# A two-layer graph network on one core: fewer table rows per piece in layer 0, two loads waited for later, layer norm by halves

### What does this kernel compute?

```python
dst = jnp.minimum((3125 * jax.random.uniform(key, (100000,)) ** 2.0).astype(jnp.int32), 99999)   # then sorted
def layer0(x, bond, pairs, kernel, bias):
    edge_mats = (bond @ kernel + bias).reshape(e, d, d)             # (100000, 32, 32)
    transformed = einsum('eij,ej->ei', edge_mats, x[pairs[:, 1]])   # pairs[:, 1] is dst
    return segment_sum(transformed, pairs[:, 0], num_segments=n)    # pairs[:, 0] is src
def layer1(y, ex, W1, b1, W2, b2, src, dst):
    m = relu(concatenate([y[src], ex], axis=1) @ W1.T + b1)
    s, cnt = segment_sum(m, dst, n), segment_sum(1, dst, n)
    return relu(where(cnt > 0, s / maximum(cnt, 1), 0) @ W2.T + b2)
x = layernorm(x + layer0(x, ...));  x = layernorm(x + layer1(x, ...))
```

### Which lines change?

- Layer 0: a piece takes 192 rows on 96 partitions in place of 256 on 128. The broadcast of `near` goes to 96 partitions, and VectorE's product works on 96 partitions. Partitions 96 to 127 of `product` and `table_rows` are cleared once, and `spread_close` is zero there. The run-time test `is_close` now asks for pieces of at most 11 nodes (192 // 17) where it asked for 15.
- The buffer `bonds` is filled by one write of ones on VectorE, where GpSimd wrote zeros and then one row of ones.
- Preparation: `node_iota` and `node_feats` are loaded last, and waited for at the end of the message stage. The early bond split (load, both halves, stores) is wholly on GpSimd and its queue.
- Layer norm of both layers goes by halves of the node tiles, with the transposes, the copies and the store of a half behind it. The second half of the node sums in the target stage has its own PSUM bank.
- Hidden stage: two buffers are cleared by VectorE in place of GpSimd.

```diff
@@ -46 +46 @@
-CLOSE_ROWS = CLOSE_CHUNKS * 128
+CLOSE_PARTS = 96
+CLOSE_ROWS = CLOSE_CHUNKS * CLOSE_PARTS
...
@@ -137 +138 @@
+    nodes_loaded = sem("nodes_loaded")
...
@@ -217 +219 @@
-        nodes_loaded = sem("nodes_loaded")
...
@@ -243 +244 @@
+                sp.dma_start(starts[:, :], span_starts.partition_broadcast(PREP)).then_inc(rows_loaded, 16)
...
-                sp.dma_start(starts[:, :], span_starts.partition_broadcast(PREP)).then_inc(rows_loaded, 16)
...
@@ -261 +262 @@
-                sp.wait_ge(early_split, 2)
-                sp.dma_start(by_segment(bond_parts_dram[0:BOND, 0:EARLY]), early_high[:, :].bitcast(F32)).then_inc(early_stored, 16)
-                sp.dma_start(by_segment(bond_parts_dram[BOND:, 0:EARLY]), early_low[:, :].bitcast(F32)).then_inc(early_stored, 16)
-                sp.dma_start(node_iota[:, :], node_row.partition_broadcast(EDGE_TILE)).then_inc(nodes_loaded, 16)
-                sp.dma_start(node_feats[:, :, :], x_nodes).then_inc(nodes_loaded, 16)
...
-                sp.wait_ge(early_stored, 32)
...
-                sp.wait_ge(nodes_loaded, 32)
+                sp.dma_start(node_iota[:, :], node_row.partition_broadcast(EDGE_TILE)).then_inc(nodes_loaded, 16)
+                sp.dma_start(node_feats[:, :, :], x_nodes).then_inc(nodes_loaded, 16)
...
+                pool.dma_start(early_whole[:, :], by_segment(bond_rows[:, 0:EARLY])).then_inc(early_loaded, 16)
...
+                pool.wait_ge(early_loaded, 16)
+                nc.gpsimd.tensor_copy(early_high[:, :], early_whole[:, :]).then_inc(early_split, 1)
...
+                pool.wait_ge(early_split, 2)
+                pool.dma_start(by_segment(bond_parts_dram[0:BOND, 0:EARLY]), early_high[:, :].bitcast(F32)).then_inc(early_stored, 16)
+                pool.dma_start(by_segment(bond_parts_dram[BOND:, 0:EARLY]), early_low[:, :].bitcast(F32)).then_inc(early_stored, 16)
+                pool.wait_ge(early_stored, 32)
...
@@ -300 +303 @@
-                act.dma_start(early_whole[:, :], by_segment(bond_rows[:, 0:EARLY])).then_inc(early_loaded, 16)
-                act.wait_ge(early_loaded, 16)
-                nc.scalar.activation(early_high[:, :], early_whole[:, :], ACT.Copy).then_inc(early_split, 1)
...
@@ -460 +460 @@
+            sp.wait_ge(nodes_loaded, 32)
...
@@ -495 +496 @@
+            dve.wait_ge(nodes_loaded, 32)
...
@@ -728 +730 @@
-        near = sb(ctx, name("near"), [128, TABLE_SLOTS, SUPER], U8)
+        near = sb(ctx, name("near"), [CLOSE_PARTS, TABLE_SLOTS, SUPER], U8)
...
@@ -736 +738 @@
+        product_cleared = sem(name("product_cleared"))
+        table_cleared = sem(name("table_cleared"))
...
@@ -772 +776 @@
-                engine.dma_start(table_rows[:, slot, w, :, :], edge_table[bass.ds(row, CLOSE_ROWS), :].rearrange("(p c) d -> p c d", c=CLOSE_CHUNKS)
+                engine.dma_start(table_rows[0:CLOSE_PARTS, slot, w, :, :], edge_table[bass.ds(row, CLOSE_ROWS), :].rearrange("(p c) d -> p c d", c=CLOSE_CHUNKS)
...
@@ -783 +787 @@
-                    sp.wait_ge(ones_set, 2)
+                    sp.wait_ge(ones_set, 1)
...
-                sp.dma_start(near[:, pair * 2:pair * 2 + 2, :], near_table[0:1, bass.ds(start, 2 * SUPER)].partition_broadcast(128)
+                sp.dma_start(near[:, pair * 2:pair * 2 + 2, :], near_table[0:1, bass.ds(start, 2 * SUPER)].partition_broadcast(CLOSE_PARTS)
...
@@ -800 +804 @@
+            sp.wait_ge(nodes_loaded, 32)
...
+            nc.vector.memset(bonds[:, :, :, :].bitcast(F32), 1.0).then_inc(ones_set, 1)
+            nc.vector.memset(product[CLOSE_PARTS:128, :, :, :], 0.0).then_inc(product_cleared, 1)
+
...
-                    nc.vector.scalar_tensor_tensor(out=by_group(product[:, slot % 2, c, :]), in0=by_group(near[:, slot, :]), scalar=close_node[:, c:c + 1],
-                                                   in1=spread_ps[:, SUPER_GROUPS * c:SUPER_GROUPS * (c + 1), 0:GROUP],
+                    nc.vector.scalar_tensor_tensor(out=by_group(product[0:CLOSE_PARTS, slot % 2, c, :]), in0=by_group(near[:, slot, :]), scalar=close_node[0:CLOSE_PARTS, c:c + 1],
+                                                   in1=spread_ps[0:CLOSE_PARTS, SUPER_GROUPS * c:SUPER_GROUPS * (c + 1), 0:GROUP],
...
@@ -882 +890 @@
+                        if c == 0 and first_use(s - 1):
+                            pe.wait_ge(product_cleared, 1)
+                            pe.wait_ge(table_cleared, 1)
...
-            pe.wait_ge(ones_set, 2)
+            pe.wait_ge(ones_set, 1)
...
@@ -897 +908 @@
-            nc.gpsimd.memset(bonds[:, :, :, :].bitcast(F32), 0.0).then_inc(ones_set, 1)
-            pool.wait_ge(ones_set, 1)
-            nc.gpsimd.memset(bonds[SPLIT * BOND:SPLIT * BOND + 1, :, :, :].bitcast(F32), 1.0).then_inc(ones_set, 1)
-
...
@@ -923 +930 @@
-            pool.wait_ge(ones_set, 2)
+            nc.gpsimd.memset(table_rows[CLOSE_PARTS:128, :, :, :, :], 0.0).then_inc(table_cleared, 1)
+            pool.wait_ge(table_cleared, 1)
...
@@ -968 +976 @@
-    def normalize(dve, step, layer, value, square, stat, root, variance_done, root_done):
+    def normalize(dve, step, part, at, value, square, stat, root, variance_done, root_done):
...
-        wide = lambda a: a.unsqueeze(2).to_broadcast([128, NODE_TILES, D])
-        step(v.tensor_reduce(stat[:, :], value[:, :, :], AX.X, ALU.add))
-        step(v.tensor_scalar(stat[:, :], stat[:, :], 1.0 / D, None, ALU.mult))
-        step(v.tensor_tensor(value[:, :, :], value[:, :, :], wide(stat[:, :]), ALU.subtract))
-        step(v.tensor_tensor(square[:, :, :], value[:, :, :], value[:, :, :], ALU.mult))
-        step(v.tensor_reduce(stat[:, :], square[:, :, :], AX.X, ALU.add))
-        step(v.tensor_scalar(stat[:, :], stat[:, :], 1.0 / D, EPS, ALU.mult, ALU.add))
+        n = at.stop - at.start
+        wide = lambda a: a.unsqueeze(2).to_broadcast([128, n, D])
+        step(v.tensor_reduce(stat[:, at], value[:, at, :], AX.X, ALU.add))
+        step(v.tensor_scalar(stat[:, at], stat[:, at], 1.0 / D, None, ALU.mult))
+        step(v.tensor_tensor(value[:, at, :], value[:, at, :], wide(stat[:, at]), ALU.subtract))
+        step(v.tensor_tensor(square[:, at, :], value[:, at, :], value[:, at, :], ALU.mult))
+        step(v.tensor_reduce(stat[:, at], square[:, at, :], AX.X, ALU.add))
+        step(v.tensor_scalar(stat[:, at], stat[:, at], 1.0 / D, EPS, ALU.mult, ALU.add))
...
-        dve.wait_ge(root_done, 1)
-        step(v.reciprocal(root[:, :], root[:, :]))
-        step(v.tensor_tensor(node_feats[:, 0:NODE_TILES, :], value[:, :, :], wide(root[:, :]), ALU.mult))
+        dve.wait_ge(root_done, part + 1)
+        step(v.reciprocal(root[:, at], root[:, at]))
+        step(v.tensor_tensor(node_feats[:, at, :], value[:, at, :], wide(root[:, at]), ALU.mult))
...
@@ -1154 +1163 @@
+        node_parts = [slice(b * BANK_TILES, min((b + 1) * BANK_TILES, NODE_TILES)) for b in range(2)]
+        EARLY_BANKS = BANK_TILES // HIDDEN_TILES
+
...
@@ -1169 +1181 @@
-                act.wait_ge(variance_done, 1)
-                nc.scalar.activation(root[:, :], stat[:, :], ACT.Sqrt).then_inc(root_done, 1)
-                for b in range(2):
+                def copy_nodes(b):
...
+
+                def take_root(b):
+                    act.wait_ge(variance_done, b + 1)
+                    nc.scalar.activation(root[:, node_parts[b]], stat[:, node_parts[b]], ACT.Sqrt).then_inc(root_done, 1)
+
+                take_root(0)
+                copy_nodes(0)
+                take_root(1)
...
+                    if b == EARLY_BANKS:
+                        copy_nodes(1)
...
@@ -1206 +1226 @@
-                pe.wait_ge(nodes_normal, 1)
-                for b in range(2):
+                def turn_nodes(b):
+                    pe.wait_ge(nodes_normal, b + 1)
...
+
+                turn_nodes(0)
...
+                    if b == EARLY_BANKS:
+                        turn_nodes(1)
...
@@ -1237 +1261 @@
-                    at = slice(b * BANK_TILES, min((b + 1) * BANK_TILES, NODE_TILES))
+                    at = node_parts[b]
...
-                normalize(dve, step, 0, value, square, stat, root, variance_done, root_done)
-                v.sem_inc(nodes_normal, 1)
+                    normalize(dve, step, b, at, value, square, stat, root, variance_done, root_done)
+                    v.sem_inc(nodes_normal, 1)
...
@@ -1349 +1373 @@
-                nc.gpsimd.memset(bond[:, :, :, :].bitcast(F32), 0.0).then_inc(bond_cleared, 1)
-                nc.gpsimd.memset(hidden[:, :, :], 0.0).then_inc(hidden_cleared, 1)
...
@@ -1380 +1402 @@
+                nc.vector.memset(bond[:, :, :, :].bitcast(F32), 0.0).then_inc(bond_cleared, 1)
+                nc.vector.memset(hidden[:, :, :], 0.0).then_inc(hidden_cleared, 1)
...
@@ -1527 +1551 @@
-        sums_ps = pb(ctx, name("sums_ps"), [COLS, ACC_BANKS * BANK])
+        all_ps = pb(ctx, name("sums_ps"), [128, ACC_BANKS * BANK])
+        sums_ps = all_ps[0:COLS, :]
...
@@ -1663 +1688 @@
+        def node_half(half):
+
```

(38 more changed lines are left out.)

### What did one profiled run look like?

One profiled execution on the slowest core, in us unless ns is written; L12 is line 12 of the kernel. 1 busy time (PEld: TensorE's weight loads), 2 busy tenths in 40 slices (PEclk: granted clock), 3 DMA queues, 4 the chain that ended last, 5 costly groups with the idle time before them and its releaser, 6 DMA issues. The chain is left out here.

```text
span 1864.6 us, 39779 instructions
## 1 busy us (share of the span) xinstructions
PE 1605.3 (86%) x11550; PEld 1302.4 (70%) x11551; DVE 1408.6 (76%) x1644; ACT 1092.1 (59%) x1609; POOL 625.9 (34%) x529
## 2 busy tenths in 40 slices
PE   4287778887999999999999689999999999999674
PEld 3144445555999999999999556666666666666564
DVE  4166667777999999999999367777777677776794
ACT  4011111224999999999999246666666566666561
POOL 0233333000000000000000188888888888886000
PEclk9999899998999999999999689999999999999655
DMA  8598998773000000000000144444444444442000
GB/s 236 145 214 205 210 209 207 157 154 66 1 0 0 0 0 0 0 0 0 0 0 0 41 95 92 103 93 93 93 92 99 85 103 93 93 98 63 1 0 10
DMA packets 191477, 146.76 MB, mean 79 GB/s; under 512 B 151177, under 2 KB 174009, under 8 KB 191442
## 3 DMA queue, kind: packets, MB, share of 16 engines
q1 hardware_dynamic: 103210, 97.22, 21.8%
q0 software_dynamic: 26928, 27.77, 7.6%
q10 hardware_dynamic: 61304, 21.35, 5.3%
HBM read 123.66 MB, written 22.09 MB: 78 GB/s over the span
## 5 line engine op out<-in xcount | busy, mean ns | idle before, releaser
L1116 PE MATMUL src_sums_ps<-src_place,src_masked 125*128 125x400 f32 x3200 | 581.9, 344 | 5.7 <-DVE src_place L1077 5.7
L1116 PEld LDWEIGHTS src_sums_ps<-src_place,src_masked 125*128 125x128 f32 x3200 | 581.6, 188 | 6.5 <-DVE src_masked L1070 6.4
L1360 POOL DMA_INDIRECT node_rows_m<-hidden_table,src_id_m x400 | 526.4, 1316 | 122.1 <-issue 114.8
L1381 DVE TENSOR_SCALAR pick_m<-index_m,consts_sb 128x1000 fp32r<-128x1000 int16 x550 | 428.0, 829 | 183.4 <-PE gather_ps_m L1512 171.2
L1512 PE MATMUL gather_ps_m<-pick_m,pair_parts 128*128 128x500 f32 x1300 | 389.2, 415 | 9.0 <-DVE pick_m L1381 9.0
L810 DVE SCALAR_TENSOR_TENSOR product_m<-near_m,consts_sb,spread_ps_m 128x1000 f32<-128x1000 uint8 x200 | 246.7, 1255 | 148.6 <-PE spread_ps_m L854 101.3
L1038 ACT ACTIVATE src_place<-node_iota,src_quarter_col 125x800 fp32r<-125x800 int16 x300 | 287.8, 960 | 52.2 <-PE src_sums_ps L1116 51.5
L1077 DVE TENSOR_SCALAR src_place<-node_iota,src_quarter_col 125x800 fp32r<-125x800 int16 x500 | 298.8, 631 | 10.0 <-PE src_sums_ps L1116 2.7
L1512 PEld LDWEIGHTS gather_ps_m<-pick_m,pair_parts 128*128 128x128 f32 x1300 | 223.9, 190 | 95.6 <-issue 45.4
L1044 ACT ACTIVATE src_place<-src_place 125x800 fp32r<-125x800 f32 x300 | 247.6, 857 | 0.0
L854 PE MATMUL spread_ps_m<-bonds_m,spread_close_sb 128*128 128x500 f32 x400 | 153.0, 467 | 103.7 <-DMA bonds_m<-bond_parts_dram 97.3
(11 more groups left out here) (139 smaller groups left out, 1373.6 us busy)
## 6 DMA issues: line engine op xcount, KB each, us to landing
table_rows_m<-edge_table ACTq DMA_DIRECT2D x400, 32.0 KB, 3.3
table_rows_m<-edge_table SPq DMA_DIRECT2D x400, 32.0 KB, 3.1
bonds_m<-bond_parts_dram SPq DMA_DIRECT2D x50, 250.0 KB, 3.7
near_m<-near_table SPq DMA_DIRECT2D x50, 250.0 KB, 3.9
index_m<-row_table SPq DMA_DIRECT2D x50, 250.0 KB
bond_m<-bond_parts_dram SPq DMA_DIRECT2D x100, 125.0 KB
bond_m<-bond_parts_dram SPq DMA_DIRECT2D x200, 62.5 KB
mask_m<-half_table SPq DMA_DIRECT2D x100, 125.0 KB, 3.1
```

The costliest lines, as they stand in the source:

```text
L1116: last = nc.tensor.matmul(sums_ps[:, a, b, 0:HALF_QUARTER], masked[:, slot, t, 2 * a:2 * a + 2, :].rearrange("p q c -> p (q c)"), place[:, ...
L1360: pool.indirect_dma_start(node_rows[:, slot, t, :], None, hidden_table, bass.IndirectOffsetOnAxis(src_id[:, at:at + 1], 0)).then_inc(rows_ ...
L1381: nc.vector.tensor_scalar(pick[:, pick_slot(h), :], index[:, slot, :], node_id[:, h:h + 1], None, ALU.is_equal).then_inc(pick_ready, 1)
```

### How long did it take before?

| | before |
|---|---|
| time, median of 3 runs | 1866.18 us |
| profiled execution, its time | 1866.22 us |
| its span | 1864.6 us |
| mean granted clock of TensorE | 0.937 |
| busy: PE / DVE / ACT / POOL | 86% / 76% / 59% / 34% |
| moved by DMA | 146.76 MB, 151177 of 191477 packets under 512 B |

### Did it help?

Change in run time: -1.6%.

| | before | after |
|---|---|---|
| time, median of 4 runs | 1865.18 us | 1836.12 us (1833.05 to 1840.24) |
| ratio | | 0.9844, 95% interval 0.9819 to 0.9869 |
| span of the profiled execution | 1864.6 us | 1831.5 us |
| moved by DMA | 146.76 MB | 137.00 MB |
| packets under 512 B | 151177 | 125809 |

The account below looks back on a forecast made before the run. The prediction took the message stage, about 360 us, to be held by DMA. Terms of 25, perhaps 9 (part given back), 5, perhaps 3 and 0 to 2 us summed to about 42 us, giving 1824 us, range 1800 to 1846.

Parts of the forecast that it names:

- The message loop: Message stage, about 360 us: 9.7 MB less of some 69 MB is 47 us of DMA; half taken, 25 us off.
- The start: Before the first matmul: one clear on VectorE and no wait for 1.2 MB of node loads bring perhaps 9 us.
- given back: Start of the message stage: part of the 9 us is lost as node loads collide with the first pieces; no size.
- The end: Target stage's node sums by halves: first half's chain runs beside the matmuls, about 6 us follow the last; 5 us off.
- The norm behind the source stage: Layer norm after the source stage: perhaps 3 us off.
- hidden stage, 0 to 2 forecast: Hidden stage: a gain of 0 to 2 us.
- The feared way: Message stage: one of 800 pieces reaching 12 nodes makes the general part run, 1200 us for 360, about 2700 us total.

### Why was the prediction right, and where it missed?

The time (1836.12 us for 1824 forecast, within 1800 to 1846) and the direction were right. The range allowed a gain of 20 to 66 us, so it would have held with terms that were quite different. It was 29 us and not 42 because the largest term was over two and a half times too large.

- **The message loop was said to be held by DMA, and 25 us were taken for 9.7 MB less. This step failed.** The loop won 9.5 us from its first matmul to its last product, 7.2 of them in 44 of its 50 pairs of supers, and with 256 rows on 128 partitions put back alone the kernel lost 9.0 us. The pace is set by the queue that issues the loads: for two supers SyncE issues ten, one behind the other, late in the loop in 6.76 us before and 6.62 us after, and it waited for 0.9 us in 300. With half of the original rows (64 partitions) the DMA engines were busy for only 0.35 of the time late in the loop, and the kernel took 1905.65 us, 69.5 us more than with 96, as one issue took 469 ns in place of 317. With the same bytes, but five of eight table loads on SyncE's queue in place of four, it took 77 us more, in part by longer register loads. A DMA share of 0.92 beside a product rate below VectorE's was read as a bound. What spoke against it stood in the same trace: between 350 and 400 us, with the share at 0.69, VectorE made 31 products where it had made 28. The Trainium skill, "DMA: Bandwidth & Descriptors", "Issuing engines are not separate DMA queues", says that loads issued from several engines share the same DMA engines, and that what is saved is issuing time, "which is usually small relative to the DMA itself". For a single load that is so here, 0.32 us for the issue against 3.1 us (median) from issue to landing; but the loads overlap and the issues of one queue don't, and so they fill it while the DMA engines are at 0.58. The Trainium skill, "Perfetto Trace Analysis", "What 'DMA-bound' means", names the issuing engine's sequencer, its track solid with DMA slices, as a bound of its own beside the DMA engines. The trace agrees in that SyncE's queue never rests (it waited for 0.9 us in 300), though the ten issues themselves are 3.2 of a pair's 6.6 us; the rest is register loads, address instructions and the gaps between them.
- **The start: 9 us were forecast, part of it given back as the late node loads collide with the first pieces. The first matmul came 9.8 us earlier, but it is not what counts.** With the node loads early again the first matmul came only 2.6 us later, yet SyncE's queue started 7.3 us later and the last product came 6.6 us later. Of the forecast's "given back" little is there: the first bond load landed 8.6 us after its issue in place of 3.8, and the queue did not wait for it. By its first bond issue the queue starts 14.7 us earlier than before the change: 7.3 us by the late node loads, 4.8 us by an end of the preparation that is earlier even without them, 2.5 us by a clear of 3.4 us in place of two in a chain. In its first five pairs the queue then takes 2.5 us more than before (37.3 against 34.8 us); this stays open, and it is so with the node loads early too (37.1 us).
- **The end, 5 us forecast, measured 4.4 us** to the last VectorE step. The chain beside the matmuls worked as described, but the first half's chain (6.4 us) is longer than the second half's matmuls (5.3 us), so the second half's chain comes 1.6 us late, and 7.8 us follow the last matmul where about 6 were forecast (11.0 before). The two sets of matmuls themselves end 1.0 us sooner, as the second no longer waits for the copy of the first.
- **The norm behind the source stage, 3 us forecast, measured 3.2 us.** The **hidden stage, 0 to 2 forecast,** won 3.9 us between its first gather matmul and its last transpose in the profiled execution, but five more traces with the same hidden stage took 658.1 to 659.9 us for it, where it was 659.9 us before and 656.0 us after: a gain there is not shown. The clears that were taken off GpSimd there do not bring its first loads forward: its first indirect load came 4.5 us after its first clear began, and now, without clears, it waits for the load of the indices and comes 4.2 us after the issue of that load.
- **The feared way, a piece of over 11 nodes, did not occur**: the fast part ran.

The main cause of the gain is that SyncE's queue, whose unbroken row of issues sets the pace of the message stage, starts earlier and gets through its row sooner: the last product comes 19.3 us earlier in the profiled execution. About 12 of these come from the earlier start (14.7 less 2.5 us), about 7 from shorter issues with 96 partitions (9.0 us came back when 128 partitions were put back). The two norms by halves bring 3.2 and 4.4 us, which all six traces of changed kernels show and no run undid. Together these are 27 us, where the medians differ by 29.

### What carries over to other kernels?

Before pricing fewer bytes, look at the timeline of the queue that issues the loads: where it never waits, the number of issues and the time of one, with the register work ahead of it, are the price, and a DMA share of 0.9 does not contradict that. What then counts is when that queue starts and not when the first matmul does: a first matmul 2.6 us later went with an end of the loop 6.6 us later. Fewer partitions in a load need not make its issue shorter; measure it. Before a small win between two marks is believed, look whether other traces with the same code have it: 3.9 us of the hidden stage did not stand in five others. When small loads take their addresses from registers, count the register load as well: five addresses took 0.5 to 1.1 us and three 0.7 us where four took 0.3 us.

### What was not expected of the hardware?

- The issue of one table load (256 B per partition) took 333 ns with 128 partitions, 317 ns with 96 and 469 ns with 64, on SyncE's queue; 344, 324 and 493 ns on ScalarE's (medians).
- One register load from SBUF took 0.30 us for four numbers (0.31 us on ScalarE), 0.67 us for three on SyncE and 0.70 us on ScalarE, 0.52 us for five on SyncE and 1.13 us for five on ScalarE. The Trainium skill, "DMA: Bandwidth & Descriptors", "Latency and other measured facts", gives a floor of about 600 ns for a `tensor_load`; the traces here, at 0.30 us, are below it.
- The same work of a queue takes longer beside more traffic: single register loads of four numbers took up to 2.06 us while GpSimd's chunks ran, and at most 0.32 us late in the loop (the changed kernel, SyncE's queue).
- A clear of 4000 numbers per partition took 3.39 us on VectorE and 3.43 us on GpSimd, whether it covered 128 partitions or 32 (VectorE), 128 or one (GpSimd).
